# Sending the operand loads of a later attention head in six pairs, spread over the next head

### Which function is being tuned?

```python
x = inputs.reshape(B, T, NUM_HEADS, HEAD_DIM).transpose(0, 2, 1, 3)
q = x * rotation_params[None, :, None, :]
k = x * entangle_params[None, :, None, :]
attn_scores = jnp.einsum('bhid,bhjd->bhij', q, k) * scale
attn_weights = jax.nn.softmax(attn_scores, axis=-1)
out = jnp.einsum('bhij,bhjd->bhid', attn_weights, v)
...
x = _layernorm(x + _L0_attn_ref(...), axis=-1)
x = _layernorm(x + _L0_xattn_ref(x, ctx_1024, ...), axis=-1)
x = _layernorm(x + _L0_ffn_ref(x, ...), axis=-1)
```

### What does the change do?

The twelve loads for head h + 3 are no longer issued in one go behind one wait. They go out as six pairs, one k part with one q part. Pair 0 waits until two units of values of head h + 1 are done, and each later pair waits for one more unit, so that the last goes out when seven are done. The first fills of the ring have no such waits; only the order of their DMAs is now k and q in turn.

```diff
+LOAD_FROM = 2
...
-    def load(sp, b, h):
-
-        for r in (0, GROUP):
-            for o, m in K_PARTS:
-                sp.dma_start(k_ring[b][r + o:r + o + DH, :].bitcast(F32), ks[m, bass.ds(h * DH, DH), :])\
+    def load(sp, b, h, heads_done=None):
+
+        for n, r in enumerate((0, GROUP)):
+            for i in range(len(K_PARTS)):
+                if heads_done is not None:
+                    sp.wait_ge(S("quads_done"), heads_done * UNITS + 2 + LOAD_FROM + n * len(K_PARTS) + i)
+                (ko, km), (qo, qm) = K_PARTS[i], Q_PARTS[i]
+                sp.dma_start(k_ring[b][r + ko:r + ko + DH, :].bitcast(F32), ks[km, bass.ds(h * DH, DH), :])\
                   .then_inc(kq_loaded[b], 16)
-            for o, m in Q_PARTS:
-                sp.dma_start(q_ring[b][r + o:r + o + DH, :].bitcast(F32), qs[m, bass.ds(h * DH, DH), :])\
+                sp.dma_start(q_ring[b][r + qo:r + qo + DH, :].bitcast(F32), qs[qm, bass.ds(h * DH, DH), :])\
                   .then_inc(kq_loaded[b], 16)
...
             if more_loads:
-                sp.wait_ge(S("quads_done"), (h + 1) * UNITS + 2)
-                load(sp, hb % RING, h + RING)
+                load(sp, hb % RING, h + RING, h + 1)
```

### What does the profiler show before the change?

One profiled execution on the slowest core, in us unless ns is written; L12 is line 12 of the kernel. 1 busy time (PEld: TensorE's weight loads), 2 busy tenths in 40 slices (PEclk: granted clock), 3 DMA queues, 4 the chain that ended last, 5 costly groups with the idle time before them and its releaser, 6 DMA issues.

```text
span 934.6 us, 15109 instructions
## 1 busy us (share of the span) xinstructions
PE 812.1 (87%) x4631; PEld 350.9 (38%) x4631; DVE 759.9 (81%) x991; ACT 613.2 (66%) x1170; POOL 192.5 (21%) x163
## 2 busy tenths in 40 slices
PE   3698999999999995999999999999999987978022
PEld 2254433333333332433333333333333322855011
DVE  4588898898999894899898989898998821968887
ACT  2033777776777773777777778777777897502065
POOL 2045504192234430000000000000000001601355
PEclk9697999999999996999999999999999999988655
DMA  9994013314140505040505050423310000000002
GB/s 257 294 262 165 32 31 41 53 18 59 13 69 1 71 2 71 1 65 7 70 2 69 2 69 14 58 32 39 53 17 2 1 2 1 1 1 0 0 0 91
DMA packets 16027, 47.60 MB, mean 51 GB/s; under 512 B 4283, under 2 KB 10955, under 8 KB 11467
## 3 DMA queue, kind: packets, MB, share of 16 engines
q1 hardware_dynamic: 15659, 46.51, 25.4%
q10 hardware_dynamic: 288, 0.07, 0.0%
HBM read 33.98 MB, written 10.49 MB: 48 GB/s over the span
## 4 chain that ended last, share of the span: by engine, by line
PE 74%; DVE 14%; issue 4%; ACT 4%; SPq 2%; DMA 1%; POOL 1%; ACTq 0%; DVEq 0%; POOLq 0%
PE ps L444 27%; PE ps L433 26%; PE ps L409 14%; DVE t L1015 5%; PE ps L399 2%; ACT t L690 2%; DVE t L1295 2%; SPq L295 2%; DVE t L1167 1%; DVE t L1100 1%; POOL t L788 1%; DMA t<-t 1%; DVE t L1401 1%; DVE t L1380 1%; DVE t L1402 0%
## 5 line engine op out<-in xcount | busy, mean ns | idle before, releaser
L1015 DVE TENSOR_REDUCE t<-ps 128x1 f32<-128x1024 f32 x512 | 605.5, 1220 | 102.3 <-PE ps L409 99.0
L690 ACT ACTIVATE t<-ps 128x512 f32<-128x512 f32 x1024 | 532.1, 602 | 165.1 <-PE ps L433 160.0
L433 PE MATMUL ps<-t,t 50*128 50x512 f32 x1024 | 362.8, 449 | 3.8 <-ACT t L690 2.7
L409 PE MATMUL ps<-t,t 48*128 48x512 f32 x1024 | 306.1, 460 | 24.3 <-DVE t L1015 13.0
L444 PE MATMUL ps<-t,t 128*32 128x512 f32 x2048 | 276.2, 612 | 15.5 <-ACT t L690 8.2
L433 PEld LDWEIGHTS ps<-t,t 50*128 50x128 f32 x1024 | 166.8, 188 | 315.3 <-ACT t L690 299.3
L788 POOL TENSOR_TENSOR t<-t,t 128x256 f32<-128x256 f32 (+5 forms) x53 | 69.3, 1319 | 620.3 <-DVE t L1039 585.5
L409 PEld LDWEIGHTS ps<-t,t 48*128 48x128 f32 x1024 | 125.4, 189 | 59.3 <-DVE t L1015 29.0
L788 POOL TENSOR_TENSOR t<-t 128x512 f32<-128x512 f32 (+4 forms) x52 | 86.7, 1669 | 53.3 <-DVE t L1167 46.2
L444 PEld LDWEIGHTS ps<-t,t 128*32 128x32 f32 x2048 | 40.5, 108 | 85.2 <-ACT t L690 43.3
L627 PE MATMUL ps<-t,t 128*128 128x128 bf16 x32 | 4.1, 310 | 40.7 <-ACT t L765 40.7
(11 more groups left out here) (184 smaller groups left out, 395.6 us busy)
## 6 DMA issues: line engine op xcount, KB each, us to landing
t<-k_parts SPq DMA_DIRECT2D x90, 128.0 KB, 6.1
t<-q_parts SPq DMA_DIRECT2D x90, 128.0 KB, 7.3
q_parts<-t SPq DMA_DIRECT2D x4, 1024.0 KB, 7.9
k_parts<-t SPq DMA_DIRECT2D x4, 1024.0 KB, 9.4
t<-x SPq DMA_DIRECT2D x4, 512.0 KB, 11.5
layer_out<-t SPq DMA_DIRECT2D x7, 256.0 KB, 2.5
t<-tab_fwd SPq DMA_DIRECT2D x1, 1728.0 KB, 7.0
t<-ctxT SPq DMA_DIRECT2D x1, 1601.0 KB, 11.7
```

The lines of the kernel that those rows point to most:

```text
L409: last = pe.matmul(mx_ps[slot][:, n, :], q_ring[b][r, tile * P:(tile + 1) * P], k_ring[b][r, k0:k0 + CHUNK], start=True, stop=True)
L433: pe.matmul(ex_bank(4 * n + c, left), k_ring[b][r, j * P:(j + 1) * P], q_ring[b][r, c * CHUNK:(c + 1) * CHUNK], start=True, stop=True).the ...
L690: act.activation(probs[4 * (n % 2) + r][:, :], ex_bank(4 * n + r, left), ACT.Exp).then_inc(S("probs_ready"), 1)
L1015: dve.tensor_reduce(mx[:, g // UNITS % 2, g % UNITS, half:half + 1], mx_ps[slot], AX.XY, ALU.max).then_inc(S("mx_free"), 1)
```

### What were the times without the change?

| | us |
|---|---|
| median of 3 runs | 937.89 (937.45 to 940.4) |
| profiled execution, its own time | 936.13 |
| its span in the trace | 934.6 |
| TensorE matmul busy | 812.1 (87%) |
| VectorE busy | 759.9 (81%) |
| ScalarE busy | 613.2 (66%) |
| DMA queue of the loads, share of 16 engines | 25.4% |

### Faster or slower?

The kernel now needs 0.73% less time.

The changed kernel took 931.69 us (median of 5 runs, 929.46 to 934.06), the kernel before 938.6 us (median of 5 runs, 937.45 to 940.4). The ratio is 0.9927, 95% interval 0.9903 to 0.9950, so 938.6 x 0.0073 = 6.9 us went.

The account below looks back on a forecast made before the run. TensorE was taken to bound the heads; of the 13.2 us lost at the loop's one jump back some 6 us would stay and 7 us go, once, giving 930.5 us, 926.5 to 934.5 in 8 of 10 cases.

Parts of the forecast that it names:

- Spreading it can only pay at the jump: Head where the loop jumps back: 56.5 us against 43.3, costing 13.2 us; elsewhere the burst of twelve loads costs nothing visible.
- Fetches behind the loads: At the jump, instruction fetches queue behind the load burst; TensorE waited 7.27 us and ScalarE 3.24 us for instructions.
- What stays of the jump: After the change the loop's jump back still costs some 6 us of 13.2, so 7 us go, once.
- The 2.7 us kept for TensorE's free fetch: At the jump, 2.7 us of TensorE's 7.27 us wait remain for a fetch with free queues.
- the 2 us kept for ScalarE's: At the jump, perhaps 2 us of ScalarE's 3.24 us wait remain.
- The 1.5 to 2 us left for the clock: At the jump, the half clock still costs 1.5 to 2 us, out of about 2.7 before.
- granted from the first stall on: At the jump, the half clock is granted from the first stall and still seen at 372 us; costs about 2.7 us.
- No late load: Last pair leaves four units, about 10 us, before its first reader, against landing near 7 us: no new wait.
- The prediction's way to a slower kernel: Pairs share queues with fetches or land late, 0.5 us per head, 3 us regained: 941.4 us; slower by over 0.3%: 0.04.

### Why was the prediction right?

**The main cause.** The whole gain is made at one point, the loop's single jump back. There ScalarE and TensorE stand without instructions until the code of the new pass has come, and before the change this met twelve loads of 128 KB that had just been issued. TensorE stood 7.27 us without instructions and ScalarE 3.24 us; with the loads gone from there they stand 2.24 and 2.26 us. These two terms are 5.0 and 1.0 us of the 6.45 us by which that head became shorter (56.45 to 50.00), another 0.3 us is the slow clock, and the median fell by 6.9 us (938.6 to 931.69). Two kernels show it to be the cause. With only the one burst at the jump moved two units later, and nothing spread anywhere, the time was 932.02 us against 938.69, ratio 0.9941 (0.9919 to 0.9963). With every other head's loads spread and late, but that one burst left in place, it was 940.21 us, ratio 1.0019 (0.9995 to 1.0042).

**"Spreading it can only pay at the jump": right.** All heads behind the one with the jump took 43.1 to 43.3 us with the burst and with the pairs, and so did most of those ahead of it. Two early heads took longer, one 44.2 us in both kernels and the next 44.55 us before and 45.66 us after the change. In that one the granted clock fell to half for a while (0.66 from 215 to 220 us before, 0.50 from 220 to 225 us after). This does not go with the pairs: two other kernels with pairs took 43.4 us there, and two with bursts 44.52 and 43.3. Ahead of these, the distance from the first maxima DMA to the second was 46.14 us before and 48.50 after; over all eight traced kernels it was 45.98 to 49.07 us with bursts and 47.71 to 49.00 with pairs, so a small cost of the pairs at that place can't be excluded by one trace each.

**Fetches behind the loads: right, with a limit.** The prediction held that instruction fetches queue behind the loads. The DMA list of one microsecond, from 363 to 364 us, shows a single instruction packet in each kernel, first before, then after the change (queue and kind: packets, MB, share of 16 engines' time):

```profile
q1 hardware_dynamic: 31, 0.12, 109.3%
q8 instruction: 1, 0.02, 12.0%
```

```profile
q8 instruction: 1, 0.02, 5.5%
```

The packet itself took 0.12 x 16 = 1.9 us in the burst and 0.055 x 16 = 0.9 us without. Before the change a second one followed from 365 to 366 us, while the last loads still ran, and only then did TensorE go on:

```profile
q1 hardware_dynamic: 19, 0.02, 18.2%
q8 instruction: 1, 0.02, 10.4%
```

The packets of 16 KB on this queue tell where the wait went. The table divides TensorE's wait at the last of them that started before TensorE worked again: from TensorE's last work to the start of that packet (negative where it started earlier), the time that the packet took, and from its end to TensorE's next work, in us.

| kernel | until it starts | packet | until TensorE works | wait |
|---|---|---|---|---|
| before | 3.80 | 1.67 | 1.80 | 7.27 |
| the change | -0.32 | 0.88 | 1.68 | 2.24 |
| pairs, but the burst at the jump | 5.10 | 1.93 | 1.65 | 8.68 |
| burst at the jump one unit later | 3.87 | 1.73 | 1.93 | 7.53 |
| burst at the jump two units later | -0.06 | 0.88 | 1.75 | 2.57 |

The last part is nearly the same everywhere (1.65 to 2.02 us in all eight traced kernels), so TensorE's wait goes with this packet, though the trace does not name the engine that a packet is for. Of the 5.03 us that TensorE gained, 4.12 are an earlier start of the packet and 0.79 its shorter time. The limit is this: the packets did not wait for the burst to end. They started at 363.16 and 365.24 us, between the loads, whose last packet ended at 366.7; after the change the first of the two had moved at 357.38 us, ahead of TensorE's wait. What held their start was not shown.

The Trainium skill, page "Runtime: NRT & Kernel Launch", section "Instruction fetch mechanics", says that prefetch is sequential, that each sequencer fetches by a DMA queue of its own, and that a taken branch outside the pages held forces a fetch before execution goes on; the trace agrees as to the branch, with 2.2 us of "issue" at the jump even when no load is under way, while of queues for instructions it shows only two, q8 and q14. The Trainium skill, page "DMA: Bandwidth & Descriptors", section "Queues, rings and completion order", says that a DMA engine goes round between its queues packet by packet. By that a fetch would not have to wait for a whole burst, and the trace agrees so far: the packets moved between the loads. With six or nine loads sent before TensorE's jump the wait was 3.87 and 3.62 us and not 7.5.

**What stays of the jump: 6 us forecast, 6.8 us measured** (50.00 against 43.2). The 2.7 us kept for TensorE's free fetch measured 2.24, the 2 us kept for ScalarE's 2.26. That the 2.7 us came so close is in part luck: they were the time from the end of the burst to TensorE's return, and the packets had not waited for that end. The 1.5 to 2 us left for the clock was too small: the engine still ran two units (the work on one tile of 128 keys each) at 1.2 GHz and lost 2.42 us, hardly less than the 2.72 before. The clock had fallen in both kernels before TensorE's own wait began: it was granted at 0.50 from 360 to 362 us before the change, with the wait from 361.44 on, and at 0.54 from 362 to 364 us after it, with the wait from 364.05 on. TensorE had by then stood idle once, while ScalarE waited at its own jump (2.34 and 1.37 us). So a shorter wait of TensorE came too late to keep the clock. The prediction had the order right (granted from the first stall on). The error is under 1 us and in a term that hardly changed.

**No late load: right.** The last pair is issued by 385 us, lands in 3 to 4 us, and its reader comes behind 394.73 us. The prediction's way to a slower kernel was a loss of 0.5 us in each of 13 heads; the heads behind the jump are as long as before within 0.1 us.

**The two units of delay against the spreading.** One unit of delay of an unspread burst is not enough, since TensorE jumps one unit after ScalarE: with it TensorE waited 7.53 us and the kernel took 936.17 us, ratio 0.9977 (0.9947 to 1.0007). Two units are (932.02 us). Spreading is not needed for the gain. Spread from the first unit on, the pairs also left TensorE a wait of only 2.20 us, but ScalarE 2.81, and the ratio was 0.9969 (0.9947 to 0.9991).

### What carries over to other kernels?

Where a long loop jumps back, look for "issue" on each engine just behind the jump, and keep large DMAs away until the last engine has jumped; engines that run a unit apart jump a unit apart. A burst of loads that costs nothing elsewhere can cost 6 us in one place, as here, so compare the periods of the heads or tiles in the trace before spreading everything: one moved wait brought nearly the whole gain. Where the operand is not needed soon, moving the burst and spreading it were both free here.

### What did the runs show that was not expected?

Behind the stall at the jump the stay at 1.2 GHz cost between 1.32 and 4.37 us in the single traces of eight kernels, without relation to the length of TensorE's wait: 1.32 us behind a wait of 8.68 us, 4.37 us behind one of 2.20 us. Differences of the clock arise ahead of this place too. From 40 to 44 us the granted clock was 0.82 in one kernel and 0.50 in another, although the first maxima matmul behind the first loads began only 0.45 us later in the latter (30.46 and 30.91 us). Here are the windows of the kernel whose one burst was moved by two units, then those of the kernel that sends the pairs from the first unit on:

```profile
40.00:44.00 4.00, 4.00 (x15) 2.33 (x14) 3.59 (x4) 0.60 (x1) 0.00 (x0) 0.82 1.05 355
44.00:48.00 4.00, 3.30 (x14) 1.83 (x13) 4.00 (x5) 0.60 (x1) 0.91 (x6) 1.00 1.14 219
```

```profile
40.00:44.00 4.00, 4.00 (x10) 2.24 (x10) 3.15 (x3) 0.60 (x1) 0.00 (x0) 0.50 1.04 356
44.00:48.00 4.00, 4.00 (x10) 1.75 (x8) 2.83 (x3) 0.00 (x0) 0.91 (x6) 0.50 1.17 198
```

Their second maxima DMAs of this layer were at 129.05 and 134.17 us, 5 us apart and long before the jump. The kernels differ ahead of it in the order of the first loads (k and q in turn in the latter). That alone does not make the clock: the changed kernel has the same order, and its clock was 0.83 from 40 to 44 us. The 5 us fit the spread of the 27 runs of the kernel before, 934.44 to 944.35 us, but no trace was taken of a long and a short one of these, so it was not shown that this is the reason. For a gain of 7 us the head's period in the trace was the steadier measure.
